# Lora passes regrouped into two of 128 rows and two row-tiled ones of 64 rows

**Trace summary.** How to read it: one execution, slowest core, us unless ns; L and a number is a source line. 1 busy time by engine, 2 the same in 40 slices (tenths; PEclk the granted TensorE clock), 3 DMA queues, 4 the chain that set the end, 5 groups by cost and what they waited for, 6 DMA issues and landing times.

```text
span 174.1 us, 4020 instructions
## 1 busy us (share of the span) xinstructions
PE 167.1 (96%) x1258; PEld 162.1 (93%) x1258; DVE 146.8 (84%) x613; ACT 56.9 (33%) x152; POOL 5.2 (3%) x15
## 2 busy tenths in 40 slices
PE   6999899999999999999999999999999999999991
PEld 4689889999999999999999999999999999999980
DVE  5266899988899898898988899889888998898893
ACT  3666936666422222212222122222222222211210
POOL 7201000000000000000000000000000000000000
PEclk9996999999999999999999999999999999999998
DMA  2983004333443333343333333332323433321105
GB/s 58 253 167 122 6 0 122 115 80 110 121 124 123 116 80 109 121 122 121 121 101 90 110 121 121 121 118 84 119 105 117 121 121 118 89 111 47 60 0 183
DMA packets 14906, 18.47 MB, mean 106 GB/s; under 512 B 5600, under 2 KB 6240, under 8 KB 14896
## 3 DMA queue, kind: packets, MB, share of 16 engines
q1 hardware_dynamic: 14800, 18.34, 34.6%
q0 software_dynamic: 96, 0.00, 0.0%
HBM read 9.95 MB, written 8.39 MB: 105 GB/s over the span
## 4 chain that ended last, share of the span: by engine, by line
PE 84%; DVE 10%; ACT 2%; issue 2%; DVEq 0%
PE ps L580 53%; PE ps L569 15%; PE ps L590 4%; PE ps L591 4%; PE ps L516 2%; PE ps L596 2%; DVE agg_bd L384 1%; DVE xb L423 1%; PE ps L548 1%; PE ps L509 1%; ACT L261 1%; ACT y_hi L292 1%; DVE ga L412 1%; DVE o_sb L452 1%; DVE o_sb L449 1%
## 5 line engine op out<-in xcount | busy, mean ns | idle before, releaser
L580 PE MATMUL ps<-wT_hi,y_hi 128*128 128x328 f32 (+1 forms) x256 | 50.1, 317 | 0.2 <-DVE o_sb L452 0.2
L580 PE MATMUL ps<-wT_hi,y_lo 128*128 128x328 f32 (+1 forms) x256 | 44.8, 297 | 0.0
L580 PE MATMUL ps<-wT_lo,y_hi 128*128 128x328 f32 (+1 forms) x256 | 44.8, 297 | 0.0
L580 PEld LDWEIGHTS ps<-wT_lo,y_hi 128*128 128x128 f32 x256 | 37.8, 188 | 0.0
L580 PEld LDWEIGHTS ps<-wT_hi,y_lo 128*128 128x128 f32 x256 | 37.7, 188 | 0.0
L580 PEld LDWEIGHTS ps<-wT_hi,y_hi 128*128 128x128 f32 x256 | 36.5, 190 | 0.9 <-DVE o_sb L452 0.3
L569 PE MATMUL ps<-agg_bd,x_sb 128*128 (+1 forms) x256 | 34.7, 280 | 0.0
L569 PEld LDWEIGHTS ps<-agg_bd,x_sb 128*128 128x128 f32 x256 | 32.4, 197 | 0.3
L292 ACT ACTIVATE y_hi<-ps 128x512 fp32r<-128x512 f32 x32 | 19.1, 597 | 38.0 <-PE ps L569 37.9
L396 DVE TENSOR_TENSOR y_lo<-ps,y_hi 128x512 fp32r<-128x512 f32 x32 | 21.9, 685 | 3.2 <-ACT y_hi L292 3.2
L423 DVE SCALAR_TENSOR_TENSOR xb<-w_sum,agg_b,x_sb 128x512 f32<-128x512 f32 x32 | 23.8, 745 | 0.0
(11 more groups left out here) (90 smaller groups left out, 139.7 us busy)
## 6 DMA issues: line engine op xcount, KB each, us to landing
x_sb<-in_x_dram SPq DMA_DIRECT2D x32, 256.0 KB, 2.7
out_dram<-o_sb SPq DMA_DIRECT2D x31, 256.0 KB, 2.0
w_nat<-in_L_ffn_W_base_dram SPq DMA_DIRECT2D x4, 256.0 KB, 3.7
out_dram<-o_sb SPq DMA_DIRECT2D x2, 128.0 KB, 2.0
w_sb<-in_L_cond_W_dram SPq DMA_DIRECT2D x2, 64.0 KB, 2.3
ga_nat<-in_L_ffn_A_dram SPq DMA_DIRECT2D x1, 128.0 KB
b_nat<-in_L_ffn_B_dram SPq DMA_DIRECT2D x4, 32.0 KB, 4.4
cond_sb<-in_cond_dram SPq DMA_DIRECT2D x1, 64.0 KB, 2.0
```

Of the source, the lines that this page charges most:

```text
L580: last = nc.tensor.matmul(out, y[:, k % 2, c], w[:, c, cols], start=(term == 0 and c == 0), stop=(term == 2 and c == C - 1))
```

**Starting point.**

| what | value |
|---|---|
| time, median of 3 runs | 175.63 us (174.58 to 177.28) |
| profiled execution: time, span | 175.88 us, 174.1 us |
| TensorE busy, 40 to 100 us | 60.00 of 60.00 us, granted clock 1.00 |
| VectorE busy, 40 to 100 us | 53.52 us |
| ScalarE busy, 40 to 100 us | 16.02 us |
| share of the chain that ended last, TensorE and VectorE | 84% and 10% |
| lora passes, lines 590 and 591 (128 rows, 256 wide) | 64 + 64, mean 284 and 280 ns |
| copy of `hsT`, line 298 (128x128) | 32, mean 277 ns |

**Task.**

```python
out = jnp.einsum('boi,bih->boh', agg_w, x) + agg_b[:, :, None]       # xf: 4096 x 512
gate_probs = softmax(xf @ gate_W.T); weights, sel = top_k(gate_probs, 2)
w_dense = zeros((T, 8)).at[arange(T)[:, None], sel].add(weights / weights.sum(-1, keepdims=True))
h = einsum('td,erd->ter', xf, A) * (w_dense[:, :, None] * 2.0)        # 8 experts x rank 8 = 64
return x + xf @ W_base.T + einsum('ter,eor->to', h, B)
```

**Modification.**

`bT_lo` is replaced by `bT_both`: its rows 0 to 63 hold the high part of B and rows 64 to 127 the low part. `hsT` has two parts for each tile, the high one and the low one of `hs`, and each of them stands on both row groups (0 to 63 and 64 to 127). ScalarE fills them with four copies of 64 rows instead of one of 128. Lora multiplies the high part by `bT_both`, one 128-row pass for each half of the columns, and the low part by `bT_hi`, one 64-row pass for each half, the two on different row groups and into different banks. The product of the low part of `hs` and the low part of B is left out. In the step of TensorE, lora comes behind the third term of the lower half instead of ahead of it. The last steps keep their order.

```diff
             def copy_hsT(t, k):
                 act.wait_ge(hsT_ps, t + 1)
-                nc.scalar.activation(hsT[:, k % 2], ps[:, HT, 0:P], ACT.Copy, scale=2.0).then_inc(hsT_ready, 1)
+                for part in range(2):
+                    for h in range(2):
+                        nc.scalar.activation(hsT[h * ER:(h + 1) * ER, k % 2, part], ps[part * ER:(part + 1) * ER, HT, 0:P],
+                                             ACT.Copy, scale=2.0).then_inc(hsT_ready, 1)
...
             nc.scalar.activation(bT_hi[:], ps[:, 7, :], ACT.Copy).then_inc(b_hi_ready, 1)
+            nc.scalar.activation(bT_both[0:ER], ps[0:ER, 7, :], ACT.Copy).then_inc(b_hi_ready, 1)
...
-            nc.vector.tensor_tensor(bT_lo[:], ps[:, 7, :], bT_hi[:].bitcast(f32), ALU.subtract).then_inc(b_lo_ready, 1)
+            nc.vector.tensor_tensor(bT_both[ER:P], ps[ER:P, 7, :], bT_hi[ER:P].bitcast(f32), ALU.subtract).then_inc(b_lo_ready, 1)
...
             def lora(t, k, bank_a, bank_b):
-                pe.wait_ge(hsT_ready, t + 1)
-                for bank, cols in ((bank_b, slice(HALF, D)), (bank_a, slice(0, HALF))):
-                    out = ps[:, bank, 0:HALF]
-                    nc.tensor.matmul(out, hsT[:, k % 2], bT_hi[:, cols], start=False, stop=False, skip_group_check=True)
-                    nc.tensor.matmul(out, hsT[:, k % 2], bT_lo[:, cols], start=False, stop=True,
+                pe.wait_ge(hsT_ready, 4 * t + 2)
+                halves = ((bank_b, slice(HALF, D)), (bank_a, slice(0, HALF)))
+                for bank, cols in halves:
+                    nc.tensor.matmul(ps[:, bank, 0:HALF], hsT[:, k % 2, 0], bT_both[:, cols], start=False, stop=False,
+                                     skip_group_check=True)
+                pe.wait_ge(hsT_ready, 4 * t + 4)
+                for h, (bank, cols) in enumerate(halves):
+                    rows = slice(h * ER, (h + 1) * ER)
+                    nc.tensor.matmul(ps[:, bank, 0:HALF], hsT[rows, k % 2, 1], bT_hi[rows, cols], start=False, stop=True,
                                      skip_group_check=True).then_inc(lora_done, 1)
...
                 base(t, k, out, cols, range(2))
+                base(t, k, out, cols, range(2, 3), lo_known=True)
                 if not first:
                     lora(t - 1, (k - 1) % SLOTS, OA + (k - 1) % 2, OB + (k - 1) % 2)
-                base(t, k, out, cols, range(2, 3), lo_known=True)
```

More of the change, by code:

```diff
@@ L87, in adaln_moe_ffn_kernel @@
         bT_hi = sb("bT_hi", [P, D], f32r)
-        bT_lo = sb("bT_lo", [P, D], f32r)
+        bT_both = sb("bT_both", [P, D], f32r)
         w_sum = sb("w_sum", [P, D])
@@ L107, in adaln_moe_ffn_kernel @@
         hs_parts = sb("hs_parts", [P, 2, 2, ER])
-        hsT = sb("hsT", [P, 2, P], f32r)
+        hsT = sb("hsT", [P, 2, 2, P], f32r)
         o_sb = sb("o_sb", [P, SLOTS, D])
@@ L462, in _ @@
             spread(agg_c, SECOND, (0, 1, 2))
-            dve.wait_ge(b_hi_ready, 1)
-            nc.vector.tensor_tensor(bT_lo[:], ps[:, 7, :], bT_hi[:].bitcast(f32), ALU.subtract).then_inc(b_lo_ready, 1)
+            dve.wait_ge(b_hi_ready, 2)
+            nc.vector.tensor_tensor(bT_both[ER:P], ps[ER:P, 7, :], bT_hi[ER:P].bitcast(f32), ALU.subtract).then_inc(b_lo_ready, 1)
             dve.wait_ge(gasum_ready, 1)
```

**After the run.** New time over old: 1.056, so slower.

The changed kernel takes 185.49 us (median of four runs, 183.47 to 186.61). The kernel before takes 175.11 us (with a fourth run, 174.45 to 177.28), so the medians lie 10.4 us apart. The ratio is 1.056, with a 95% interval of 1.050 to 1.062: slower by 5.6%. It leaves out the slowest run of each kernel, over 1.5% above its fastest, so it isn't quite that of the two medians.

The account below looks back on a forecast made before the run. TensorE was taken to set the pace at 4.70 us a tile, with little slack in the loop through VectorE; 28 x 0.13 = 3.6 us of waiting plus 0.5 at the end, on 175.6, gave 179.8 us, range 177 to 182.5.

Parts of the forecast that it names:

- the side: Whole kernel: slower than before, 179.8 us against 175.6, with chances of 0.58 slower, 0.36 within 2% and 0.06 faster.
- the tight loop: Steady loop: TensorE waits for VectorE's addition, which waits for the later lora; 0.80 us from addition to tile, 0.13 us more per tile.
- the price of the 64-row pair: Lora on TensorE: two 64-row passes side by side save one 0.12 us pass a tile, 3.7 us over 32, lost in the wait.
- it makes no difference whether the pair runs together: Lora pair: the saved pass vanishes in the wait either way, since VectorE's first addition needs only the first of the two.
- The end: After the loop: nothing hides ScalarE's four copies, some 1.1 us at 277 ns; estimated to add 0.5 us.

**Why the prediction was wrong.**

The main cause: each tile goes from 128-row passes to 64-row passes and back, and at both switches TensorE loads the new weights only when the pass before is almost at its recorded end (less than 0.1 us before it), instead of beside it from its start. That costs more than the saved pass gives. With the row tiling alone put into the kernel before, in its old order, a tile takes 4.97 us instead of 4.72 and the kernel 182.7 us instead of 174.5. With the row tiling alone taken out of the changed kernel, a tile takes 4.82 us instead of 5.01 and the kernel 180.3 us instead of 185.5. In both pairs the runs don't overlap (174.1 to 177.3 and 181.1 to 184.3 us; 183.5 to 186.6 and 178.3 to 181.1 us).

- **What was right: the side, and the tight loop.** I forecast slower, 179.8 us, because lora comes later, VectorE's addition with it, and the next tile waits for that. In the changed kernel with full passes in place of the 64-row ones, where only this wait is left, the tile starts 0.05 us after VectorE's second addition and takes 4.82 us, 0.10 us more than before; I had put 0.13 us on this wait. From VectorE's first addition to the next tile the changed kernel takes 0.81 us (104.83 to 105.64), where I had 0.80. That the kernel with full passes comes so near to my number, 180.3 us, is in part luck: the wait was put too high by 0.03 us a tile and the end too low by 0.5 us.
- **The step that failed: the price of the 64-row pair.** I gave it one ordinary slot of TensorE, so that a tile saves a pass: start 0.12 us after the last full pass, result 0.28 us later, next pass 0.12 us behind. Measured, it starts 0.20 us after the last full pass, the result takes 0.38 us, the next pass comes 0.32 us after the pair, and that pass is recorded from its own uncovered weight load on, so the ones behind it are late by another 0.1 us (from the mixing's start to the next tile 0.91 us in most tiles, and also with the pair on one row group, where most tiles don't wait for VectorE, against 0.81). Together the stretch from the first lora pass to the next tile has 0.64 + 0.91 = 1.55 us in place of 0.47 + 0.81 = 1.28, so 0.27 us more on TensorE alone, although there is a pass less. Measured for the whole tile: 4.72 to 5.01, 0.29 us; 28 of them give 8.25 of the 10.7 us by which the profiled executions differ.
- **The parts don't add up.** The wait alone costs 0.10 us a tile and the switches alone 0.25, but both 0.29: a stream that is already held up by its switches reaches the wait later and finds it nearly over. In the changed kernel 23 of 28 tiles start 0.91 or 0.92 us after the mixing, about as where no tile waits, and five 1.01 us after it.
- **That it makes no difference whether the pair runs together** was wrong too. I had argued that VectorE's first addition needs only the first of the two. With TensorE as the limit each slot counts: with the two passes on one row group a tile takes 5.09 us instead of 5.01 in the profiles. The kernel's time, 185.93 us in a single run against 183.47 to 186.61, doesn't show it.
- **The end** was too cheap. Four copies of `hsT` for the last tile take 1.16 us instead of 0.28, and from the start of tile 30 to the end of the last addition 1.00 us more go by; I had estimated 0.5. It is the copies: with four of them and full passes the end takes 11.59 us, with two of them and row tiling 10.61, as before. The order alone, 175.0 us, isn't to blame for anything that can be measured (ratio 1.003, 0.999 to 1.006).

The Trainium skill says of such a change, in "TensorEngine Tiling (Array Packing)", section "Key Properties": "Changing tiling mode (not just tile) drains the TensorE". The traces agree: 0.20 us from the last full pass to the pair and 0.32 us from the pair to the pass behind it, against 0.12 without a switch; no such gap when all passes have 128 rows, and none between two 64-row passes, on one row group or on two.

**What to carry to other kernels.**

Don't put two row-tiled passes into a stream of full ones to save one pass: here the way in and out cost TensorE 0.27 us net a tile after the 0.12 us saved. Where the smaller contraction is wanted, either fill the unused rows with another product, as the four full passes do here at 0.12 us each, or gather so many row-tiled passes in a row that one way in and out is paid for all of them. No run here tries the second; by these numbers (0.39 us for the way in and out, 0.12 us saved by each pair) I estimate that it takes four pairs in a row. And read a move in the order of passes by the wait it lengthens: it cost nothing (4.73 us) while its result was ready at the second of four passes, and 0.1 us a tile (4.82) where it was ready at the third (that kernel also makes four copies of `hsT`, but its tiles start right behind VectorE's second addition).

**What the runs showed of the hardware.**

- At a change of row size the weights are loaded 0.20 us (into the pair) or 0.32 us (out of it) after the start of the pass before, and the pass is recorded from the start of its load; without a change they load 0.12 us ahead of their pass, beside the one before. So what the 382 ns of a 64-row pass have over the 282 ns of a full one is its load: it isn't the price of a shorter contraction. With the pair on one row group the second 64-row pass, whose load runs beside the first, is recorded with 0.28 us (at 102.71), and in the kernel before a full pass that had to wait for ScalarE, and whose load isn't covered either, with 0.38 us (at 169.48).
- Two 64-row passes on different row groups and into different banks start within 0.01 us (both at 106.40). On one row group the second result comes 0.12 us after the first, and the two loads fill 0.29 us from 102.48 (the second starts at 102.59), so the second load runs beside the first pass. The Trainium skill, in "TensorE: Matmul & The Clock Gate", section "Part 3: Packing small matmuls — row/col tiling", has about 4 ns between the starts of tiles, and with that the trace agrees. In its list of what overlaps, that section has a weight load overlap a running matmul "only when row_grp differs". Measured here they overlap on the same row group too, between two full passes (load and pass before it both at 102.99) and between two 64-row ones (load at 102.59, pass before it from 102.48); what stopped the overlap in these runs is the change of row size.
